# Products that nobody reads in TensorE's idle stretches of a five-layer graph network

**Trace summary.** The page is one execution under the profiler, slowest core; times in us unless marked ns, Lnnn a source line. Parts: engine busy times, 40 slices in busy tenths (PEclk is TensorE's granted clock), DMA queues, the critical chain, the costliest instruction groups (busy, mean ns, idle before and its releaser), DMA issues.

```text
span 667.9 us, 12631 instructions
## 1 busy us (share of the span) xinstructions
PE 602.1 (90%) x5319; PEld 370.4 (55%) x5319; DVE 331.5 (50%) x663; ACT 260.9 (39%) x569; POOL 71.9 (11%) x90
## 2 busy tenths in 40 slices
PE   4788798969999887999997999997999998999976
PEld 3666687745555544844446644456544458444456
DVE  6897999989999817422113421124411225101034
ACT  0277967746676716502115411127211227012142
POOL 5450136500222100000000000000000000000000
PEclk9798999998999988999998999998999998999999
DMA  6980000000000000100000100000100000100033
GB/s 189 315 227 6 2 4 27 6 5 3 5 4 3 4 6 1 28 5 1 1 2 1 32 1 1 2 1 1 32 1 1 1 2 1 32 1 1 1 98 96
DMA packets 13320, 19.22 MB, mean 29 GB/s; under 512 B 2263, under 2 KB 7397, under 8 KB 13251
## 3 DMA queue, kind: packets, MB, share of 16 engines
q1 hardware_dynamic: 12099, 16.00, 7.9%
q0 software_dynamic: 1152, 2.20, 1.5%
HBM read 16.26 MB, written 1.60 MB: 27 GB/s over the span
## 4 chain that ended last, share of the span: by engine, by line
PE 59%; DVE 2%; ACT 1%; issue 0%; POOLq 0%; DVEq 0%
PE bank L1309 39%; PE bank L1373 10%; PE bank L1345 8%; PE bank L1339 2%; ACT h L1426 1%; DVE bn_stats L1530 1%; DVE h L1551 0%; DVE h L1552 0%; PE bank L1356 0%; PE bank L251 0%; DVE h L1571 0%; ACT bn_small L1439 0%; DVE bn_small L1545 0%; DVE bn_small L1544 0%; DVE bn_small L1546 0%
## 5 line engine op out<-in xcount | busy, mean ns | idle before, releaser
L1309 PE MATMUL bank<-adj,h_pieces 128*128 128x504 bf16 (+1 forms) x1372 | 263.5, 351 | 0.0
L1309 PEld LDWEIGHTS bank<-adj,h_pieces 128*128 128x128 f16 x1372 | 123.0, 97 | 141.4 <-issue 10.2
L1530 DVE BATCH_NORM_STATS2 bn_stats<-bank 128x6 f32<-128x504 f32 (+1 forms) x70 | 42.8, 627 | 220.3 <-PE bank L1345 219.7
L965 ACT ACTIVATE adj<-bank 128x450 bf16<-128x450 f32 x175 | 95.4, 548 | 67.5 <-PE bank L828 54.3
L1417 ACT ACTIVATE aggT<-bank 128x504 f32<-128x504 f32 x24 | 14.2, 590 | 261.0 <-PE bank L1345 223.7
L852 PE MATMUL bank<-h,adj 128*17 128x40 f32 (+11 forms) x1752 | 78.8, 205 | 16.8 <-DVE h L638 11.7
L443 DVE TENSOR_TENSOR h<-iota_lo,h 128x1536 bf16<-128x1536 bf16 (+2 forms) x95 | 87.5, 921 | 8.3 <-PE bank L828 7.2
L828 PE MATMUL bank<-h 128*128 128x75 bf16 x1064 | 69.2, 201 | 19.7 <-DVE h L443 17.3
L452 PE MATMUL bank<-adj,h_pieces 128*128 128x450 bf16 x343 | 83.4, 355 | 1.6 <-issue 1.6
L828 PEld LDWEIGHTS bank<-h 128*128 128x128 bf16 x1064 | 55.0, 99 | 51.0 <-DVE h L443 30.4
L1373 PE MATMUL bank<-weights,h 128*128 128x128 f32 (+1 forms) x500 | 66.7, 302 | 18.3 <-DVE h L1552 18.3
(11 more groups left out here) (145 smaller groups left out, 332.0 us busy)
## 6 DMA issues: line engine op xcount, KB each, us to landing
adj<-attr SPq DMA_DIRECT2D x1, 2524.5 KB
adj<-attr SPq DMA_DIRECT2D x1, 1963.5 KB, 15.3
weights<-wpack SPq DMA_DIRECT2D x5, 323.0 KB
out<-h SPq DMA_DIRECT2D x6, 256.0 KB
adj<-attr SPq DMA_DIRECT2D x1, 1402.5 KB, 7.4
adj<-attr SPq DMA_DIRECT2D x2, 561.0 KB, 5.1
h<-mpack SPq DMA_DIRECT2D x5, 179.0 KB
adj<-order SPq DMA_DIRECT2D x2, 202.0 KB, 3.3
```

The costliest lines, as they stand in the source:

```text
L965: nc.scalar.activation(out_view(u), bank_view(n % CNT_BANKS), ACT.Copy).then_inc(s_ev, 1)
L1309: last = nc.tensor.matmul(agg_ps[b][:, 0:w], hp[:, k, s, :], adj[:, k, c * LW:c * LW + w], start=(k == 0 and s == 0), stop=stop and s == p ...
L1530: V.bn_stats(stats[:, h, ds(c * 6, 6)], w1_ps[b][h][:, 0:cols]).then_inc(st_last if last and h == 1 else st_done, 1)
```

**Starting point.**

- time, median of 3 runs: 663.9 us (662.63 to 664.17)
- the profiled execution's own time: 669.72 us
- its span: 667.9 us
- mean granted TensorE clock: 0.968
- TensorE busy: 602.1 us, 90%
- VectorE busy: 331.5 us, 50%
- ScalarE busy: 260.9 us, 39%

**Computes.**

```python
def gin_conv(h, src, dst, edge_attr, w1, b1, bn_w, bn_b, w2, b2, ew, eb):
    edge_emb = edge_attr @ ew.T + eb
    agg_x = segment_sum(h[src], dst, num_segments=n) + h        # n = 3125, 128 features
    agg_e = segment_sum(edge_emb, dst, num_segments=n) + eb
    h = concatenate([agg_x, agg_e], axis=1) @ w1.T + b1         # 256 hidden
    mean = jnp.mean(h, axis=0)
    var = jnp.mean((h - mean) ** 2, axis=0)
    h = relu((h - mean) * rsqrt(var + 1e-5) * bn_w + bn_b)
    return h @ w2.T + b2                                        # 128
h = maximum(layernorm(x), 0)
for l in range(5):
    h = gin_conv(h, ...)
    if l < 4: h = relu(h)
return x + h
```

**Modification.** Products with no reader are issued at four places: 45 of 128 columns before the first block's own products, four of 450 columns behind its last one, four of 504 columns at the start of the second block, behind its first wait, and fifteen of 504 columns between `hidden` and `project` of every layer. They write banks that are free at the time.

```diff
+WARM_START, WARM_TAIL, WARM_FLAG, WARM_NORM = 45, 4, 4, 15
...
                     begun = set()
+                    pe.wait_ge(s_iota, 1)
+                    for n in range(WARM_START):
+                        nc.tensor.matmul(agg0_ps[1][:, 0:P], iota_lo[:, :], iota_lo[:, :], start=True, stop=True)
                     for i in range(LEAD):
                         attr_step(i)
...
                     last.then_inc(s_agg0, 1)
+                    for n in range(WARM_TAIL):
+                        nc.tensor.matmul(att_ps[1][:, 0:CW], adj[:, 0, 0:P], adj[:, 0, 0:CW], start=True, stop=True)
...
                 @block.tensor
                 def _(pe):
+                    def keep_busy(n):
+
+                        for _ in range(n):
+                            nc.tensor.matmul(agg_ps[1][:, 0:LW], adj[:, 0, 0:P], adj[:, 0, 0:LW], start=True, stop=True)
+
...
                         hidden(l, CHUNKS - 1, 0)
+                        keep_busy(WARM_NORM)
                         for u in range(UNITS):
                             project(l, u, final)
...
                     pe.wait_ge(ones_done, 1)
                     pe.sem_inc(rest_free, 1)
+                    keep_busy(WARM_FLAG)
                     for c in range(CHUNKS):
                         hidden(0, c, c % 2)
                         if c == 1:
                             bounds(0)
+                    keep_busy(WARM_NORM)
                     for u in range(UNITS):
                         project(0, u, False)
```

**Predicted.** TensorE was taken to bound the kernel from the barrier on, mostly VectorE before it. Gains of 10.7 - 0.3 + 0.7 = 11.1 us off 663.9 gave 652.8 us, with 8 chances in 10 for 650.5 to 656.0.

**Effect.** Run time stayed within half a per cent, down by 0.39%.

The changed kernel took 661.2 us (median of 20 runs, 660.06 to 663.65) against 663.9 us (20 runs, 661.98 to 665.32): a ratio of 0.9961, with a 95% interval of 0.9952 to 0.9970. That is 2.6 us less, where 11.1 were forecast.

The account below looks back on a forecast made before the run.

Parts of the forecast that it names:

- The fillers ahead of the projections end in time and hold the clock: Before each layer's projections: fifteen fillers, 3.2 us, end about 0.4 us before the normalisation; the clock should stay at full level.
- They bring 10.4 us over five layers: Projections: 2.9 us gained in layer 0 and 4 x 1.95 us behind it, 10.7 us, less 0.3 us for ScalarE.
- The 11.2 us per layer: Projections at full clock: VectorE's additions 1.78 us apart, against 13.16 us taken (layers 1 to 4) and 14.10 (layer 0).
- ScalarE just keeps up: Projections: some 2.1 us of ScalarE work per unit, starting two and a half units ahead; 0.3 us taken off.
- The fillers beside the barrier gain 0.7 us: At the barrier: 1.7 us of slow products avoided, against four fillers (0.9 us) and perhaps 0.1 us for the tail ones.
- The tail fillers: Fillers behind the first block's last product: they may hold the barrier for 0.1 us.
- The small products at the start: The 45 at the start run while TensorE waits for first data at 8 us; VectorE paces that stage: no gain.
- The strongest way to the other side: Projections and barrier: fillers at half speed run 2.8 us past the gap five times, 679.6 us; slower by over 0.3%: 0.03.

**Why the prediction was wrong.**

```profile
L1273 PEldq COMPARE_BRANCH  x1: 3855/3855/3855, 240.8 to 240.8; - x1
```

```profile
L1267 PEldq COMPARE_BRANCH  x1: 358/358/358, 244.9 to 244.9; - x1
```

The branches of the other engines took 50 to 72 ns in both. Behind its branch TensorE began 3.95 us after the memset that releases it instead of 0.60. Its clock fell as well, but it did so in the profile of the kernel before too, so the loss of 4.0 us up to the first projection is 3.35 us of late start and 0.7 us by the fillers beside the barrier.

Two changes of the code show that the landing place alone does this. The kernel before, with 49 products added to the path that is never taken and nothing added to what is executed, became slower by 5.2 us (669.8 against 664.6), with a branch of 3.50 us and nearly the same late start (3.74 us). The whole change, with that path made shorter so that the jump lands 166 instructions earlier, took 657.1 us instead of 661.2 (0.9879 of the kernel before instead of 0.9961); its branch took 0.36 us again, and TensorE began 0.5 us behind the memset.

Point by point, with each step as the forecast had it:

- **The fillers ahead of the projections end in time and hold the clock.** Right. They took 3.35 us by the trace (3.2 forecast) and left 0.45 us of the 3.64; the granted clock over 265 to 270 us was 1.00 instead of 0.50, and 46 products were executed in these 5 us instead of 23.
- **They bring 10.4 us over five layers.** Too much: alone they brought 8.6 us by the ratio to the kernel before (0.9871, interval 0.9855 to 0.9888; medians 656.3 and 664.6). The 11.2 us per layer were estimated from the spacing of VectorE's additions and measured 11.53, so each of layers 1 to 3 gained 1.63 us instead of 1.95 and layer 0 2.57 instead of 2.9. The last layer gained only some 1.2 us from the start of its projections to the end (19.15 to 17.92 us): there VectorE waits for the input of the residual, which is still being loaded, and TensorE waits for VectorE. These are the rows of the changed kernel's timeline:

```profile
644.30 1.41 DVE L1572 TENSOR_TENSOR h<-bank,weights 128x512 f32<-128x512 f32 x2 [3.27 <-DMA h_pieces<-x]
645.13 7.96 PE L1384 MATMUL bank<-weights,h 128*128 128x128 f32 x68 [0.15 <-DVE h L1572]
```

- **ScalarE just keeps up.** Right: at full clock TensorE never waited for a ReLU behind the first unit of layers 0 to 3, and the additions came 1.79 us apart.
- **The fillers beside the barrier gain 0.7 us.** This is the step that failed. The tail fillers did not hold the barrier (1.72 us from the last real product's end to the memset's end, with or without them). The four behind it took 0.8 us at full clock. In the changed kernel they cost 0.7 us net: 1.63 us for themselves at the lower clock, less 0.94 us that the first two chunks behind them took less. TensorE began 3.95 us behind the memset, the clock had fallen by then, and the third chunk began 11.01 us behind the memset, against 6.97 in the kernel before. With the late landing taken away, by the shorter path, it began at 6.04 us. The forecast counted the new products as time on TensorE only, and not as length of the program ahead of a jump. In place of the +0.7 us stands a loss of 4.0 us between the memset's end and the first projection (24.0 us instead of 20.0). By the runs the sum comes out near the measurement: the whole change with the shorter path gave 8.0 us by the ratio (0.9879, interval 0.9846 to 0.9912), the late landing took 5.0 us of it (24.0 us against 19.1 with the shorter path), and 3.0 us are left where 2.6 were measured. Whether the fillers beside the barrier bring anything once the landing is right is open: against one profile without them in which the clock fell they gained 0.9 us, and against another in which it stayed up they cost 0.6 us.
- **The small products at the start change nothing.** Right for the time they take. The first 44 attribute products went faster (1.68 us instead of 2.97), but the next ones began when VectorE was ready, at 11.5 us in both. The first block ended at 239.1 to 240.0 us in three profiles with these fillers and at 238.4 to 239.8 in four without them (the slow profile of the kernel before, 243.3 us, left out). Their harm is that they are 90 of the 98 instructions; without them, though, the changed kernel still took 660.5 us, since with the other 8 TensorE got through two of the barrier's fillers and then stood still for 2.77 us in the middle of them.
- **The strongest way to the other side was a clock that falls in spite of the fillers.** That did not happen: ahead of the projections it stayed up in all five layers. It fell at the barrier, behind 4.91 us in which TensorE was idle, and there it had fallen in the kernel before too.

What the branch waits for is inferred, and fetching is what fits. The instruction queue moves blocks of 16 KB, and in the first 243 us of the kernel before it moved 26 of them,

```profile
q8 instruction: 26, 0.43, 0.8%
```

while TensorE went through some 6,660 instructions, so 256 to a block. In the changed kernel the same queue moved one such block inside the wait, from 242.30 to 243.26 us, and TensorE's first product came 1.5 us behind it; with the shorter path TensorE had begun before the block came (product at 242.20 us, block from 242.74 us). The DMA view of the changed kernel from 240.8 to 244.8 us has it in this line:

```profile
q8 instruction: 1, 0.02, 1.5%
```

The jump spans 440 instructions, 1.7 blocks. From its start it reaches either the next block or the one behind that, by where the start lies. Counted in the built programs (a bf16 product as two instructions, an f32 product as four, all else as one) the runs put the boundary at 7114 or 7115. The kernel with the projection fillers alone lands at 7099, runs 16 instructions and then stands still 0.78 us. The changed kernel without the fillers at the start lands at 7107, runs 7 or 8 and stands still 2.77 us. With all fillers and the path 80 instructions shorter it lands at 7117 and starts 3.4 us behind the memset. The changed kernel as it stands and the kernel before with the longer path land at 7197 and start 3.95 and 3.7 us behind it. With all fillers and the path 166 instructions shorter it lands at 7031 and does not wait. What fits all of them is that the block next to the one with the jump is there at the landing, and that the one behind it is fetched only then.

The Trainium skill, "Runtime: NRT & Kernel Launch", section "Instruction fetch mechanics", says that a sequencer's instructions come in blocks of 16 KB, 256 instructions, fetched in sequence by a queue of its own, and that a taken branch to a target outside the current two blocks has to wait for a fetch. The runs agree on the size and on the wait: TensorE's branch took 3.4 to 3.9 us in the three kernels that start late, and 0.36 us in the others. The same section gives TensorE a store of 2,048 instructions, in which a jump of 440 would stay; there the measurements decide, and in them TensorE waited for a target one block behind the next.

What stays open: by the two profiles the five layers gained some 8.7 us and the barrier lost 4.0, which leaves 4.7 us, 2 us more than the medians show. The profile of the kernel before was its slowest execution (mean granted clock 0.968, where 14 other executions of it had 0.971 to 0.978), so its stretches need not be the usual ones; no run shows where the 2 us lie. And no run tested why the clock held through 2.3 us of idle time at the barrier in one profile and fell in two others with the same products around it.

**What to carry to other kernels.**

Instructions have a place as well as a duration. Where the program has jumps, as over a rarely taken path, any edit ahead of the jump, even in code that is never executed, moves the landing point against the 16 KB blocks, and this alone was worth 5 us here. If an engine begins late behind a jump and the profile gives "issue" as the reason, look at how long the jump instruction itself took, count instructions to the landing point, and shorten the skipped path (or move it out of the way) before judging what the edit did. Time an edit's parts apart: the fillers ahead of the projections alone were more than three times as good as all the fillers together.

**What the runs showed of the hardware.**

- A jump over 440 instructions took TensorE 0.36 us where it landed ahead of a certain place in the program and 3.86 us where it landed behind it; jumps over 360 and 538 instructions to behind it took 3.35 and 3.50 us, one over 274 to ahead of it 0.36 us. The start came 3.95 us behind its release instead of 0.60. In the kernel without fillers and with the longer path, the granted clock was 0.50 from 243 to 248 us behind this wait, and the first four f32 products took 3.56 us (3.09 in the kernel before, 1.85 at full level).
- Running on to that place soon after landing cost the rest of the wait: 0.78 us after 16 instructions, among them f32 products that took 1.85 us together, and 2.77 us after 7 or 8, with two products that took 0.58 us together.
- An idle stretch of TensorE of about 2.3 us behind a busy one lowered the clock in two profiles (first four f32 products 3.09 and 3.10 us) and left it up in a third (1.85 us); with the idle stretch cut to 1.48 us by fillers it stayed up in the one profile that shows it.
